# Window attention stage: the output projection in front of the values on TensorE, and the convolution sums behind the first half's softmax sum on VectorE

**Trace summary.** How to read it: one execution, slowest core, us unless ns; L and a number is a source line. 1 busy time by engine, 2 the same in 40 slices (tenths; PEclk the granted TensorE clock), 3 DMA queues, 4 the chain that set the end, 5 groups by cost and what they waited for, 6 DMA issues and landing times. The chain is left out here.

```text
span 4684.4 us, 101973 instructions
## 1 busy us (share of the span) xinstructions
PE 3907.5 (83%) x37625; PEld 2373.7 (51%) x37625; DVE 3628.1 (77%) x7244; ACT 2176.1 (46%) x4132; POOL 2122.0 (45%) x1521
## 2 busy tenths in 40 slices
PE   3888888888888888875999999968887888788885
PEld 2555555555555555553777777743333333333431
DVE  4677777777777777763888888848888888888886
ACT  2655555555555555541444444434443444344431
POOL 2444444444444444430000000007888888888887
PEclk8577888777878777877999999979998899899986
DMA  2003222233333332413454554524334333433332
GB/s 58 15 29 69 61 65 60 49 72 72 72 72 72 71 68 59 84 45 82 132 140 134 137 138 133 138 54 75 60 59 85 74 58 59 85 63 70 59 59 44
DMA packets 623252, 355.00 MB, mean 76 GB/s; under 512 B 555008, under 2 KB 583680, under 8 KB 616576
## 3 DMA queue, kind: packets, MB, share of 16 engines
q1 hardware_dynamic: 509952, 323.92, 28.1%
q0 software_dynamic: 112896, 25.74, 6.3%
HBM read 241.46 MB, written 151.46 MB: 84 GB/s over the span
## 5 line engine op out<-in xcount | busy, mean ns | idle before, releaser
L1724 POOL DMA_INDIRECT y_out<-codes_d,code x768 | 1197.8, 1560 | 278.7 <-issue 186.7
L1158 PE MATMUL psum<-lev_hi,mats 112*112 112x448 f32 x2560 | 791.1, 391 | 33.3 <-DVE lev_lo L1273 28.8
L1539 PE MATMUL psum<-codes,x_s 64*128 64x512 f32 x1536 | 503.8, 737 | 223.9 <-DVE code L1823 219.0
L525 POOL TENSOR_TENSOR prob<-prob,inv 113x784 f32<-113x784 f32 x256 | 390.7, 1536 | 597.9 <-DVE inv L863 596.8
L525 POOL TENSOR_TENSOR prob<-prob,top 113x784 f32<-113x784 f32 x256 | 404.0, 1578 | 521.7 <-DVE top L852 521.6
L1823 DVE FIND_INDEX8 code<-best,psum 128x8 uint32<-128x512 f32 x784 | 535.9, 693 | 0.0
L1816 DVE MAX8 best<-psum 128x8 f32<-128x512 f32 x784 | 506.5, 688 | 26.4 <-PE psum L1542 13.9
L1158 PEld LDWEIGHTS psum<-lev_hi,mats 112*112 112x112 f32 x2560 | 451.0, 178 | 148.1 <-issue 34.1
L1158 PE MATMUL psum<-lev_lo,mats 112*112 112x448 f32 x1280 | 497.9, 389 | 0.0
L1715 POOL TENSOR_TENSOR norm<-spread,minus_half 128x1 f32<-128x1 f32 x16 | 18.2, 1137 | 1015.3 <-DVE spread L143 1015.3
L745 PE MATMUL psum<-x_pad,w_conv 64*64 64x392 f32 x4608 | 459.6, 538 | 16.6 <-issue 11.5
(11 more groups left out here) (184 smaller groups left out, 7424.6 us busy)
## 6 DMA issues: line engine op xcount, KB each, us to landing
bands_d<-parts_d SPq DMA_DIRECT2D x56, 756.0 KB, 11.1
mats<-bands_d SPq DMA_DIRECT2D x128, 245.0 KB
ctx_d<-ctx_t SPq DMA_DIRECT2D x16, 1792.0 KB, 11.2
x_in<-in_x SPq DMA_DIRECT2D x16, 1568.0 KB, 6.5
resid_d<-x SPq DMA_DIRECT2D x16, 1568.0 KB, 5.9
gated_d<-acc SPq DMA_DIRECT2D x64, 392.0 KB, 2.9
x_in<-resid_d SPq DMA_DIRECT2D x16, 1568.0 KB, 6.8
g_in<-gated_d SPq DMA_DIRECT2D x16, 1568.0 KB, 15.2
```

The source lines that it names most:

```text
L525: pool.tensor_tensor(rows, rows, by[b][:, HSC * h:HSC * h + HSC].unsqueeze(2) .broadcast_to([LN, HSC, TOK]), op).then_inc(done, 1)
L1158: ins = pe.matmul(bank[NB * l + h][0:RPW, 0:IH * RP], mats[l][b][:, part, o, :], x, start=(o == 0 and n == 0), stop=(o == NMAT[l] - 1 and ...
L1539: pe.matmul(banks[m], x_s[g % 2][p, k, :], codes[p, :], start=True, stop=False)
L1724: pool.indirect_dma_start(dst, None, codes_d, bass.IndirectOffsetOnAxis(ap=code[j % RING][m][:, 0:1], axis=0), compute_op=ALU.add).then_in ...
```

**Old kernel.**

- time, median of 3: 4679.13 us
- profiled execution, its own time: 4686.37 us
- its span in the profile: 4684.4 us
- TensorE matmul busy: 3907.5 us (83%)
- VectorE busy: 3628.1 us (77%)
- ScalarE busy: 2176.1 us (46%)
- GpSimd busy: 2122.0 us (45%)
- TensorE clock granted, mean over the span: 0.853

**Computes.**

```python
x = x + window_attention(_gn(x), qkv_w, qkv_b, proj_w, proj_b, bias_table)   # windows 7x7, 4 heads of 16
x = x + conv3x3_then_matmul(_gn(x), kernel, bias, W)                          # folded into one 3x3 conv

# window attention, per window of 49 tokens and per head
q, k, v = split(xw @ qkv_w + qkv_b)
attn = softmax(q @ k.T * hd ** -0.5 + rel_bias)
out  = concat_heads(attn @ v) @ proj_w + proj_b

def _gn(v, G=32, eps=1e-05):     # mean and variance over H, W and the channels of a group
    ...
```

**Change tried.** On TensorE, the projection of row R - 1 is issued in front of the values of row R + 1 in place of behind them. On VectorE, what empties a finished convolution piece at spot "B" (`convolved`, then `conv_stats_of`) or a context piece there (`context`) stands behind `row_stats` and the first half's `sums` in place of in front of them. No instruction is added or removed.

```diff
@@ TensorE, pair
                         turn(R, b, 0)
                         if front:
                             scores(R + 1, r + 1, 1)
-                            values(R + 1, r + 1)
                         if back:
                             project(R - 1, 4 * R + 2)
+                        if front:
+                            values(R + 1, r + 1)
                         tail_work("B")
                         turn(R, b, 1)
@@ VectorE, pair
                             conv_input(t - 1, 0)
                         if r == 3 and tail:
                             conv_input(t - 1, 3)
-                        tail_done(r, "B")
                         if back:
                             row_stats(*row)
                         if front:
                             sums(R + 1, 1 - b, 0)
+                        tail_done(r, "B")
                         if r == WPR - 1 and tail:
```

**Predicted.** The prediction took the first stage to be bound by TensorE and VectorE waiting for each other in a loop; 7.5 us a pair over about 14 pairs made 105 us, so 4574 us, with a range of 4515 to 4640 us.

**After the run.** New time over old: 0.9663, so faster.

The changed kernel took 4520.77 us (median of 4, 4514.74 to 4532.78) against 4679.66 us before (4 runs): 159 us less, ratio 0.9663, 95% interval 0.9645 to 0.968. Its profiled execution took 4532.78 us, its span 4531.0 us.

The account below looks back on a forecast made before the run.

Parts of the forecast that it names:

- The loop of waits between the two engines: First stage: TensorE and VectorE, neither full, wait for each other; time taken from VectorE's waits mostly shortens the row.
- The wait for the projection: VectorE before the residual add, 119.5 us in 64 rows; most of the 1.87 us a row goes.
- A new wait for the exponentials: VectorE wants their sum earlier, values come 0.93 us and more later; takes back much in rows without a long prelude.
- the case for a slower kernel (4730 us): Exponentials, later by the projection, set the row's end everywhere, 0.4 us a row on 128 rows; chance of slower 0.10.
- The context piece: One context piece, emptied later, holds back the next convolution by about 1 us in one row of eight.
- The sum of 7.5 us a pair of images: Hand-carried through one pair: rows gain 0 to 2 us, one loses about 0.5; about 14 pairs give 105 us.
- would give more: Fewer long gaps on TensorE may keep it more often at its higher clock level; no size given.

**Why the prediction was right in its direction and short in its size.**

The main cause of the 159 us: VectorE's two waits for TensorE shrank (for the projection from 1.87 to 0.13 us a row, for the convolution from 68.8 to 0.0 us per 1000 us), and TensorE's values matmuls ran at the higher clock level in two rows of eight where they had run at the lower in all of 11 pairs, behind gaps that had become shorter (1.94 to 1.51 us and 2.98 to 2.36 us). Each is about half. This was measured with extra matmuls whose result nobody reads, put into TensorE's gaps in three rows of eight: with them in both kernels the reorder is worth 77 us of the 159, and alone they take 97 us off the kernel before, with its order untouched. The two parts are not apart from each other: those matmuls alone also cut VectorE's two waits from 2.94 to 1.84 us a row. That it was the shorter gaps that kept the clock up in the changed kernel is argued from these runs, not shown by itself.

Point by point:

- The loop of waits between the two engines bounds the stage, and idle time taken from VectorE shortens the row. Right: VectorE's waits for the projection, the convolution, the scores and the exponentials fell together from 3.40 to 2.35 us a row, and the row went from 15.6 to 14.5 us.
- The wait for the projection mostly goes. Right: 119.5 us in 64 rows became 8.9 us in 69.
- A new wait for the exponentials takes part of it back. Right: 73.7 us in 69 rows, 1.1 us a row, after 0.0 before. It never became the whole price, as the case for a slower kernel (4730 us) had it.
- The context piece (a piece of the third block's first projection) emptied later holds back the next convolution. The mechanism was right. The size was put at about 1 us in one row of eight, with 0.5 us lost in the row. The trace shows 1.5 us more idle time and another 1.7 us as the convolution behind it ran at the low clock; the row grew by 2.1 us in the mean. With the context pieces put back in front of the sums, it shrank from 15.69 to 13.40 us, and the kernel took 4514.84 us, a gain of 6 to 15 us that is hardly clear of the spread.
- The sum of 7.5 us a pair of images, 105 us in all, was mis-sized: the trace shows 10.3 us a pair. (The 7.5 us were called 40% of the 23.5 us of idle time a pair; they are 32% of it.) The step that failed is that the rows were carried through one pair at the durations they had, and the clock was left as "would give more" without a price, though four of the eight rows of a pair held one: values at 2.93 us where other rows had 1.60 us. The two rows in which the level rose gained 3.2 and 4.0 us, and the kernel before gained 3.8 and 3.9 us there by the extra matmuls alone. Without the clock the hand sum was too high: 105 us against the 77 us measured at a like clock. The two errors partly cancelled, and that the time fell within the range, near its lower end, is in part luck.
- Not foreseen: that the two halves need each other. The projection's place alone gave 59 us, the sums' place alone 57 us, 43 us short of both together. With the first alone, the wait for the projection turned into one for the convolution (68.8 to 117.9 us); with the second alone, the wait for the projection stayed (108.0 us). In either case the low clock stayed in part of the rows (the values of the two rows that both changes together bring to the high level were slow in 3 and 8 of 11 pairs with the projection's place alone, in 8 and 11 with the sums' place alone). That the missing 43 us are this clock is not shown: with the extra matmuls in, the sums' place was worth 28 us and the projection's place on top of it 49 us, and the projection's place alone was not run with them.

**What to carry to other kernels.**

Where two engines wait for each other in a loop, shortening the wait of one also shortens the gaps of the other; if that other is TensorE and some of its matmuls run at the low clock right behind a gap, price those rows twice: the wait, and the matmuls at the durations that the high level shows in the neighbouring rows. Before a reorder is built for its waits, matmuls that do nothing, put in the gap, tell in one run whether the clock has something to give: here 97 us. With them in both kernels, two runs tell how much of the reorder's gain is left at a like clock: here 77 of 159 us. And when work is moved back on an engine, look up who waits for it: a piece moved by one sum held up the convolution of the same row.

**What the runs showed of the hardware that was not expected.**

- Extra work made the kernel faster: in each pair of images, 1.15 us of matmuls that nobody reads in a gap of 1.94 us, 2.05 us in one of 2.98 us and 1.82 us in a third of 2.58 us took 97 us off the 4681.71 us.
- A gap before a row did not alone decide the level. In the changed kernel the values of row 5 (of the rows 0 to 7 of a pair) ran at 1.60 us behind a gap of 2.36 us, while in the kernel before those of row 4 ran at 2.93 us behind 1.94 us in all 11 pairs. With the projection's place changed alone, the values of row 4 were slow in 3 of 11 pairs. The changed kernel's row 5:

```profile
1085.07 0.88 PE L676 MATMUL psum<-k_heads,q_t 64*49 64x196 f32 x16 [2.36 <-DVE prob L847]
...
1086.73 1.60 PE L689 MATMUL psum<-wv,xw 64*98 64x64 f32 x32
```

- Where the low clock falls can change from pair to pair of one execution. Before, the values of rows 0, 4, 5 and 7 were slow in all 11 pairs; after, those of row 0 in 7 and of row 7 in 8. The changed kernel spread from 4514.74 to 4532.78 us, and with the extra matmuls in it, which left none slow in row 7, from 4503.17 to 4507.84 us. That the clock makes the spread is not shown: the kernel before took 4678.07 to 4680.75 us beside the changed one, but 4655.25 to 4687.82 us on another chip.
